# An AdaLN block on one core: where the raw projection weights wait, when they are split, and the modulation in two halves

## What was changed

Raw Wv and Wk now share the buffer of v, where raw Wq and Wv lay, and both are split ahead of the first steps. Raw Wq lies in the buffer of `ga`, so the load of `ga` waits for its low part. The modulation is made in two halves with a semaphore each: the first (shift, scale and gate of the attention) ahead of the first steps, the second behind the first group's transposes. The DMA queue's order becomes: the first half of `wmod`, Wv, Wk, the second half, Wq, and, once the second half of the modulation is made, Wo and the gates. TensorE's wait for the gates ahead of the steps is gone; in its place are waits ahead of the first projection by wq and ahead of the first scores.

```diff
@@ -211,7 +211,7 @@
         U_ODD, U_EVEN = EXTRA[:, 0, :], EXTRA[:, 1, :]
         KTR, S = SCORES[:, :, 0:GT // 2], SCORES[:, :, GT // 2:GT]
         HT = [K, SCORES[:, 1, :]]
-        MODS, GATES = SCORES[:, 0, :], NUM[:, 0, :]
+        MODS, GATES = [NUM[:, 1, :], SCORES[:, 0, :]], NUM[:, 0, :]
         KTR_S = SCORES[:, :, :].rearrange("p h (x t i) -> p h x t i", x=2, t=NCH)
         U = [(U_EVEN, U_ODD)[ch % 2][:, ch // 2 * VW:(ch // 2 + 1) * VW] for ch in range(NCK)]
         def o_bank(u):
@@ -220,7 +220,7 @@
 
 
 
-        wmod_loaded = sem("wmod_loaded"); small_loaded = sem("small_loaded"); w_loaded = [sem(f"w_loaded{i}") for i in range(5)]
+        wmod_loaded = [sem(f"wmod_loaded{i}") for i in range(2)]; small_loaded = sem("small_loaded"); w_loaded = [sem(f"w_loaded{i}") for i in range(5)]
         hi_split = sem("hi_split"); lo_split = sem("lo_split")
         consts_ready = sem("consts_ready"); ones_ready = sem("ones_ready"); fills = sem("fills")
         silu_e = sem("silu_e"); silu_step = sem("silu_step"); silu_ps = sem("silu_ps"); siluT_ready = sem("siluT_ready")
@@ -253,18 +253,19 @@
         qk_flat, qs_flat, res_flat = qk_sb[:, CK:CK + 2 * GT], wide(qs_sb[:, :, :], "a n"), wide(x_res[:, :, :], "c d")
         wmod_part = [[p_flat[:, 0:3 * D], qk_flat[:, 0:3 * D]], [qs_flat[:, 0:3 * D], res_flat[:, 0:3 * D]]]
         W = KT * P_DIM
-        WQ, WV, WK, WO0, WO1 = range(5)
+        WV, WK, WQ, WO0, WO1 = range(5)
 
         def kept(t, raw):
 
             return [(wide(t[:, i * (t.shape[1] // len(raw)):(i + 1) * (t.shape[1] // len(raw)), :], "k n"), r) for i, r in enumerate(raw)]
 
-        big_w = [(w_hi["wq"], w_lo["wq"], [v_flat[:, 0:W]]), (w_hi["wv"], w_lo["wv"], [v_flat[:, W:2 * W]]),
-                 (w_hi["wk"], w_lo["wk"], [p_flat, qk_flat]),
+        ga_flat = wide(ga[:, :, :], "b d")
+        big_w = [(w_hi["wv"], w_lo["wv"], [v_flat[:, 0:W]]), (w_hi["wk"], w_lo["wk"], [v_flat[:, W:2 * W]]),
+                 (w_hi["wq"], w_lo["wq"], [ga_flat]),
                  (wo_hi[:, 0:PT // 2, :], wo_lo[:, 0:PT // 2, :], [res_flat]),
                  (wo_hi[:, PT // 2:, :], wo_lo[:, PT // 2:, :], [qs_flat])]
-        LOADS = [1, 8, 2, 1, 1]
-        SPLIT_AT = {0: (WQ,), 1: (WV,), 3: (WK,), 4: (WO0, WO1)}
+        LOADS = [8, 1, 1, 1, 1]
+        SPLIT_AT = {0: (WQ,), 4: (WO0, WO1)}
         SMALL = 3
         MOD_A = 4
         ROW_STORES = 7
@@ -288,9 +289,11 @@
             sp.dma_start(ba_raw[:, :], ba.partition_broadcast(128)).then_inc(small_loaded, 16)
             sp.dma_start(wa[:, :, :], Wa.rearrange("(k p) n -> p k n", p=128)).then_inc(small_loaded, 16)
             sp.dma_start(x_in[:, :, :], tokens[0]).then_inc(x_loaded, 16)
-            for half in range(2):
+            def load_mods(half):
                 for kt in range(KT):
-                    sp.dma_start(wmod_part[half][kt], wm[:, kt, half * 3 * D:(half + 1) * 3 * D]).then_inc(wmod_loaded, 16)
+                    sp.dma_start(wmod_part[half][kt], wm[:, kt, half * 3 * D:(half + 1) * 3 * D]).then_inc(wmod_loaded[half], 16)
+
+            load_mods(0)
 
             def load_weight(n, src):
                 raws = big_w[n][2]
@@ -299,7 +302,6 @@
                     sp.dma_start(raw.rearrange("p (k n) -> p k n", n=src.shape[1]),
                                  src[i * rows:(i + 1) * rows].rearrange("(k p) n -> p k n", p=128)).then_inc(w_loaded[n], 16)
 
-            load_weight(WQ, Wq)
             wv_heads = Wv.rearrange("(k p) (b q h d) -> k b h p q d", p=128, b=2, q=PAIRS // 2, h=2)
             for kt in range(KT):
                 for half in range(2):
@@ -307,13 +309,16 @@
                         at = kt * P_DIM + (half * 2 + hd) * (P_DIM // 4)
                         sp.dma_start(big_w[WV][2][0][:, at:at + P_DIM // 4].rearrange("p (q d) -> p q d", d=DH),
                                      wv_heads[kt, half, hd]).then_inc(w_loaded[WV], 16)
-            sp.wait_ge(mod_ps, 1)
             load_weight(WK, Wk)
+            load_mods(1)
+            load_weight(WQ, Wq)
+            sp.wait_ge(mod_ps, 2)
             load_weight(WO0, Wo[0:P_DIM // 2])
             load_weight(WO1, Wo[P_DIM // 2:])
             sp.wait_ge(gates_step, 4)
             sp.dma_start(gates_dram.rearrange("s b d -> b s d"), gates).then_inc(gates_stored, 16)
             sp.wait_ge(gates_stored, 16)
+            sp.wait_ge(lo_split, WQ + 1)
             sp.dma_start(ga[:, :, :], gates_dram[0].partition_broadcast(128)).then_inc(ga_loaded, 16)
 
             def store_rows(T, sT):
@@ -454,7 +459,7 @@
                 if u == 7 and exists(T + 2):
                     ln_apply(T + 2, (2, 3))
                 if leads(T) and u == 4:
-                    pool.wait_ge(lo_split, WV + 1)
+                    pool.wait_ge(lo_split, WK + 1)
                     pool.memset(v_sb[:, :, :, DH:VW], 1.0).then_inc(ones_ready, 1)
 
             attention_steps(pool, step)
@@ -470,6 +475,9 @@
                 for part, raw in kept(hi, raws):
                     ins = act.activation(part, raw, ACT.Copy)
                 ins.then_inc(hi_split, 1)
+
+            split_weight(WV)
+            split_weight(WK)
 
             def v_out(T, half, t):
                 act.wait_ge(v_ps, T * 8 + half * NCH + t + 1)
@@ -560,21 +568,24 @@
                                   ident[0:BATCH, 0:BATCH])
             mm.then_inc(silu_ps, 1)
             pe.wait_ge(siluT_ready, 1)
-            pe.wait_ge(wmod_loaded, 16 * 2 * KT)
-            for m, sec in enumerate(SECTION):
-                for kt in range(KT):
-                    col = (m * KT + kt) * BATCH
-                    cols = slice((sec % 3) * D + kt * 128, (sec % 3) * D + (kt + 1) * 128)
-                    for k2 in range(KT):
-                        pe.matmul(MODS[:, col:col + BATCH], wmod_part[sec // 3][k2][:, cols], silu_t[:, k2, :],
-                                  start=(k2 == 0), stop=(k2 == KT - 1))
-            for g in range(2):
+
+            def modulation(half):
+                pe.wait_ge(wmod_loaded[half], 16 * KT)
+                for m, sec in enumerate(SECTION):
+                    if sec // 3 != half:
+                        continue
+                    for kt in range(KT):
+                        col = (m * KT + kt) * BATCH
+                        cols = slice((sec % 3) * D + kt * 128, (sec % 3) * D + (kt + 1) * 128)
+                        for k2 in range(KT):
+                            pe.matmul(MODS[half][:, col:col + BATCH], wmod_part[half][k2][:, cols], silu_t[:, k2, :],
+                                      start=(k2 == 0), stop=(k2 == KT - 1))
                 for k2 in range(KT):
-                    mm = pe.matmul(GATES[0:BATCH, g * D:(g + 1) * D], silu_t[:, k2, :],
-                                   wmod_part[g][k2][:, 2 * D:3 * D], start=(k2 == 0), stop=(k2 == KT - 1))
-            mm.then_inc(mod_ps, 1)
-            pe.wait_ge(mod_ready, 3)
-            pe.wait_ge(gates_step, 3)
+                    mm = pe.matmul(GATES[0:BATCH, half * D:(half + 1) * D], silu_t[:, k2, :],
+                                   wmod_part[half][k2][:, 2 * D:3 * D], start=(k2 == 0), stop=(k2 == KT - 1))
+                mm.then_inc(mod_ps, 1)
+
+            modulation(0)
 
             def three_pass(dst, pairs):
 
@@ -654,7 +665,7 @@
                         pe.wait_ge(h32_ready, T * 2 + 3)
                 after(pe, v_ready, n - 1 if half == 1 and t == 3 else n)
                 if isinstance(T, int) and T == 0 and n == 0:
-                    pe.wait_ge(lo_split, WV + 1)
+                    pe.wait_ge(lo_split, WK + 1)
                 pe.wait_ge(h_lo_ready, T * 2 + 2)
                 for hd in range(2):
                     tok = slice(t * CH + hd * CK, (t + 1) * CH + hd * CK)
@@ -710,6 +721,10 @@
                         pe.wait_ge(lo_split, WK + 1)
                     k_bank_free(T, u)
                     project(Ta, sa, pa, "wk", K, k_ps)
+                    if isinstance(Ta, int) and a == 0:
+                        pe.wait_ge(lo_split, WQ + 1)
+                        q_bank_free(T, 3)
+                        q_bank_free(T, 4)
                     after(pe, q_ready, a)
                     q_bank_free(T, u)
                     project(Ta, sa, pa, "wq", Q, q_ps)
@@ -780,8 +795,13 @@
                 dense_job(T, s, u, 1)
                 if not u:
                     transpose_o()
+                if leads(T) and u == 0:
+                    modulation(1)
                 if exists(Ta):
 
+                    if isinstance(Ta, int) and a == 0:
+                        pe.wait_ge(mod_ready, 4)
+                        pe.wait_ge(gates_step, 4)
                     pe.wait_ge(k_ready, a + 1)
                     pe.wait_ge(q_ready, a + 1)
                     after(pe, kd_ready, a)
@@ -972,11 +992,17 @@
                 ln_stats(0, ch)
             ln_variance(0)
 
-            dve.wait_ge(mod_ps, 1)
```

(15 more changed lines are left out.)

## The program it belongs to

```python
mod = (silu(c) @ wmod).reshape(8, 6, 1, -1)
sa, ca, ga, sb, cb, gb = (mod[:, i] for i in range(6))
ga, gb = ((2 * (g >= 0) - 1) * maximum(abs(g), 0.25) for g in (ga, gb))
h = layernorm(x) * (1 + ca) + sa
q, k, v = elu(h @ Wq) + 1, elu(h @ Wk) + 1, h @ Wv      # 16 heads
a = sigmoid(h @ Wa + ba + 2)
# per head, token by token: S = a S + k v^T; z = a z + k; o = (q S) / (q z + eps)
x = x + ga * (o @ Wo)
h = layernorm(x) * (1 + cb) + sb
x = x + gb * top2_experts(h)
```

## Baseline

| what | value |
|---|---|
| time, median of 3 | 3385.74 us |
| profiled execution's own time | 3387.09 us |
| its span | 3385.4 us |
| busy: PE, DVE, ACT, POOL | 96%, 73%, 54%, 42% |
| PE busy, 0 to 10 / 10 to 20 / 20 to 30 / 30 to 40 us | 0.35 / 9.58 / 2.06 / 5.69 us |
| the 8 loads of Wv, time to issue them | 9.00 us |
| group 1's load of `x_in`, and the load of `ga` ahead of it: issue to landing | 4.9 us (median with group 0's), 4.5 us |
| high part of Wv on ACT, low part on DVE | 1.90 us, 2.40 us |

### Profiler output for the unedited kernel

How to read it: one execution, slowest core, us unless ns; L and a number is a source line. 1 busy time by engine, 2 the same in 40 slices (tenths; PEclk the granted TensorE clock), 3 DMA queues, 4 the chain that set the end, 5 groups by cost and what they waited for, 6 DMA issues and landing times. The chain is left out here.

```text
span 3385.4 us, 129353 instructions
## 1 busy us (share of the span) xinstructions
PE 3242.3 (96%) x51114; PEld 2751.5 (81%) x51114; DVE 2475.3 (73%) x6682; ACT 1815.1 (54%) x4493; POOL 1433.2 (42%) x1117
## 2 busy tenths in 40 slices
PE   6999999999999999999999999999968999999999
PEld 5888888888888888888888888888866877777777
DVE  5777777777777777776777777777647887877886
ACT  4666666666666666666666666666633222222221
POOL 3444445545544444454554444455431222222222
PEclk8999999999999999999999999999988999999999
DMA  4222222222222222222223222222221111111110
GB/s 142 78 78 74 77 78 80 79 75 75 85 86 78 77 80 73 78 78 78 75 80 92 78 76 81 78 78 72 72 67 63 39 38 51 39 39 39 51 38 26
DMA packets 158629, 238.74 MB, mean 71 GB/s; under 512 B 30232, under 2 KB 82504, under 8 KB 157768
## 3 DMA queue, kind: packets, MB, share of 16 engines
q1 hardware_dynamic: 158024, 230.33, 21.7%
HBM read 194.58 MB, written 35.67 MB: 68 GB/s over the span
## 5 line engine op out<-in xcount | busy, mean ns | idle before, releaser
L442 POOL TENSOR_TENSOR qs_sb<-lam_bc,qk_sb 128x512 f32<-128x512 f32 x256 | 531.4, 2076 | 1085.0 <-DVE qk_sb L925 950.6
L546 ACT ACTIVATE kd_sb<-bank_scores,decay 128x64 f32<-128x64 f32 x2048 | 446.1, 329 | 287.5 <-PE bank_scores L800 278.2
L908 DVE SCALAR_TENSOR_TENSOR s_mid<-s_mid,lam_bc,bank_dense 128x65 f32<-128x65 f32 x1536 | 433.8, 282 | 56.7 <-DVE s_mid L908 2.4
L450 POOL TENSOR_TENSOR oT_lo<-oT,oT_hi 128x512 fp32r<-128x512 f32 x256 | 327.6, 1280 | 81.8 <-ACT oT_hi L523 81.6
L505 ACT ACTIVATE qk_sb<-bank 128x512 f32<-128x512 f32 x512 | 316.7, 619 | 54.9 <-PE bank L585 36.9
L507 ACT ACTIVATE qk_sb<-qk_sb 128x512 f32<-128x512 f32 x512 | 323.3, 631 | 16.2
L960 DVE TENSOR_TENSOR p_sb<-bank_scores,decay 128x512 f32<-128x512 f32 x256 | 176.5, 690 | 204.7 <-ACT kd_sb L546 202.9
L583 PE MATMUL bank<-wv_hi,h_hi 128*128 128x256 f32 x1024 | 308.2, 301 | 12.9 <-DVE wv_lo L828 9.5
L931 DVE TENSOR_TENSOR_SCAN decay<-a_bc,eye 128x512 f32<-128x512 f32 x256 | 311.1, 1215 | 2.4 <-DMA a_bc<-rows_dram 2.2
L1286 DVE SCALAR_TENSOR_TENSOR acc<-bank,comb,acc 128x256 f32<-128x256 f32 x512 | 230.2, 476 | 103.1 <-ACT acc L1154 93.6
L800 PE MATMUL bank_scores<-qk_sb 64*64 64x128 f32 x8192 | 287.5, 276 | 9.3 <-ACT oT_hi L523 4.3
(11 more groups left out here) (199 smaller groups left out, 8627.1 us busy)
## 6 DMA issues: line engine op xcount, KB each, us to landing
a_bc<-rows_dram SPq DMA_DIRECT2D x512, 128.0 KB, 3.1
lam_bc<-rows_dram SPq DMA_DIRECT2D x512, 128.0 KB
x_in<-in_L_attn_x_dram SPq DMA_DIRECT2D x32, 512.0 KB, 5.9
x_res<-in_L_attn_x_dram SPq DMA_DIRECT2D x32, 512.0 KB, 4.0
x_dram<-x_res SPq DMA_DIRECT2D x32, 512.0 KB, 2.9
x<-x_dram SPq DMA_DIRECT2D x32, 512.0 KB, 3.3
out_dram<-x SPq DMA_DIRECT2D x32, 512.0 KB, 2.9
ew_raw<-in_L_ffn_expert_W_dram SPq DMA_DIRECT2D x8, 256.0 KB, 5.4
```

Source lines behind the costliest of these rows:

```text
L442: pool.tensor_tensor(qs_sb[:, na, :], lam_bc[na][:, :], q_sb, ALU.mult).then_inc(qs_ready, 1)
L450: pool.tensor_tensor(oT_lo[:, u, :], oT32[:, :], oT_hi[:, u, :].bitcast(F32), ALU.subtract).then_inc(oT_lo_ready, 1)
L546: ins = act.activation(kd_sb[:, t, hd * DH:(hd + 1) * DH], KTR[:, hd, t * CK:(t + 1) * CK], ACT.Copy, scale=decay[:, hd, t, CK - 1:CK])
L908: dve.scalar_tensor_tensor(dst, src, lam_bc[nb][:, (ch + 1) * CK - 1:(ch + 1) * CK], U[ch], ALU.mult, ALU.add).then_inc(state_step, 1)
```

## On the chip

The edit hardly moved the run time (-0.33%).

The changed kernel takes 3374.03 us (median of 8 runs, 3369.23 to 3377.20). The kernel before, timed beside it, takes 3383.72 us (median of 8, 3380.57 to 3389.33). The ratio is 0.9967, 95% interval 0.9958 to 0.9976: about 11 us faster, 8 to 14 by the interval, or 9.7 us between the medians.

A forecast was written before the change was run, and what follows sets the result against it. The prediction took TensorE as busy for nearly all of the span from about 60 us, so only the lead-in counts: 9 to 10 us earlier, part given back, net 3 to 10, most likely 7; 3378.5 us, range 3374.5 to 3383.5.

The forecast's parts named there:

- the low parts of Wv and Wk leave the path: Lead-in: v starts near 25 us, 9 us earlier; the first projection by wk near 35, 10 us earlier.
- part is given back through the load of group 1's tokens: Lead-in: load issued near 31 to 33 us instead of 28.65, delaying VectorE's decay products, ending near 37.5 to 40.
- the halves of the modulation matter: Lead-in: first half from about 8.2 to 13.3 us, second, released by its late load, from about 19.3 to 24.4.
- only the lead-in changes and its shift reaches the end "almost whole": Whole kernel: TensorE is busy nearly throughout from about 60 us, so the lead-in's gain, most likely 7 us, carries through.
- The strongest way to slower: Lead-in: clock falls before the modulation's second half, taking 10 us for 5; time about 3389; chance of slower 0.04.

## Looking back

### Why the prediction was right in most of its mechanism and wrong in its size

**The main cause.** The change made the kernel 9.7 us faster by medians (ratio 0.9967, 0.9958 to 0.9976), and most of it is the lead-in: VectorE's first scan of a decay for the attention moved from 52.64 to 44.11 us, and over five traces the 620th of 51,114 TensorE products came 7.8 us earlier. With Wv and Wk split behind the first h instead of ahead of the first steps the lead-in lost 3.5 of these us and the kernel took 3378.75 us against 3375.34 for the changed one. The other 4.3 us stayed with the rest of the change: Wk loaded before the modulation, an order of the splits other than the old one, and transposes that no longer wait for the gates (18.67 instead of 22.96 us). These were not parted.

**That the low parts of Wv and Wk leave the path** was forecast, with v near 25 and the first projection by wk near 35 us: measured 26.07 and 35.35. The step is right; that the times came so near is in part luck. The loads of Wv were to take 9.00 us to issue and took 6.5, so the high part of Wk was done at 17.8 us and not 19. The normalised tokens were to be ready at 16.5 and were ready at 18.6, since one GpSimd instruction took 2.1 us longer. And the second half of the modulation was to wait for its late load; it followed the transposes at 20.43 us with no idle time, so the transposes held it and not the load.

**That part is given back through the load of group 1's tokens** was forecast, with its issue at 31 to 33, its landing at 36 to 38 and decay products ending between 37.5 and 40: measured 31.24, 36.75 and 38.43. Right, and tested: with that load put ahead of the gates' store the decay products started at 31.82 instead of 37.21 us, some 2 us of that from transposes that happened to start earlier, and the kernel took 3371.49 us for 3375.34, with intervals that overlap.

**That the halves of the modulation matter.** The forecast let the first tokens go ahead of the second half, and saw its late end as the price. With the modulation whole the kernel took 3371.03 us, no slower than the changed one's 3375.34. The halves bought little here, since the normalised tokens were ready only at 18.6 us, and a whole modulation let the transposes start at 19.7. What they are worth where the tokens are ready at 16.5 us was not parted from the other effects.

**That only the lead-in changes and its shift reaches the end "almost whole"** is the step that failed. The forecast took a lead-in shift of 7 us for the whole gain. The shift was 7.8, and 7.3 of it was still there at the 41,200th product, so that far it held; but by the traces 10.5 us had arrived at the 45,200th product and 11.7 at the last. In all three traces of the kernel before, TensorE stops for 1.6 to 1.9 us near 2491 us and for 2.1 to 2.3 near 2345, as instructions are loaded. The first of these is gone in all five traces of the changed kernel and its variants, and 2.0 us with it; the second is gone in three of them. Two idle waits added to the kernel before, which move its later TensorE code by one instruction where the change moves it by two, took both stops away and put the 45,200th product 4.4 us earlier, with a lead-in no shorter. So the change also moved the code, a term that the forecast put at nothing and that no row of the lead-in could show. How much of the timed gain this is stays open: with the two waits alone the ratio is 0.9995, 0.9985 to 1.0005, and a second timing of the changed kernel, 0.9956 to 0.9978, is 7.4 to 14.9 us, which the lead-in's 7.8 alone would satisfy.

**The size of the range.** 3378.5 with a low end of 3374.5 was counted from the first three runs of before, 3384.83 to 3385.99. Over the eight runs timed beside the change it spread from 3380.57 to 3389.33 and the changed kernel from 3369.23 to 3377.20, so a range for a gain of a quarter of a per cent needed this spread on top of the lead-in's 3 to 10 us. Of the 4.5 us between 3378.5 and 3374.03, 2.0 are the base, 3385.74 for 3383.72, and 2.5 the gain, 7.2 for 9.7. From the old base the measured gain would have given 3376.0 us: that the time fell below the range hangs on the base.

**The strongest way to slower** was a clock that falls ahead of the second half of the modulation and makes 10 us of its 5. That half ran from 20.43 to 25.66 us, 5.2 us, but not at full clock. The view prints 1.00 for this stretch only because the list of granted clocks begins at 29.18 us. The half's products are 0.21 us apart, as in the first half and in the kernel before, and the products of v right behind it keep a spacing of 0.21 us that goes with a recorded 0.50 in the kernel before. Where that kernel's list begins with a full clock, at 19.98 us, the last product of its modulation follows at 0.29 us instead of 0.43. So the forecast's 5 us was a price at half clock already, and doubling it was a wrong price. Two more traces of the kernel before show the same spacing up to 40.2 and 38.8 us, where their lists begin: the half clock of the lead-in is no accident of the first trace. What the changed kernel had sooner is the full clock, from 29.18 us; what that gave was not parted from the rest.

### What to carry to other kernels

Weight preparation that no input delays can go ahead of the first data's arrival, when its buffers are free early; but follow every in-order queue behind the piece that moves, here a load of the next tokens that gave back some 3 us. A clock printed as 1.00 ahead of a trace's first clock record is no measurement: compare the spacing of like products with a stretch whose clock is recorded. A change of a few microseconds at the start of a long unrolled program also moves all later code: compare the two traces product by product at several places, and take two or three traces of each kernel before a difference in the middle is put down to the change.

### What the runs showed of the hardware

Several stops of 1 to 2.3 us inside runs of like TensorE products stand at the same product numbers in the three traces of the kernel before, with no semaphore behind them, and a 16 KB instruction load starts 0.1 to 0.8 us ahead of each of the two that were looked at. Two idle waits 2.4 ms earlier, one TensorE instruction more by the trace, moved the load from 0.7 to 4.3 us ahead of the later place, and the stop was gone. The Trainium skill's page "Runtime: NRT & Kernel Launch", section "Instruction fetch mechanics", says that instructions are refilled in blocks of 16 KiB while the engine runs, at a cost that is mostly hidden. The block's size agrees with the trace; this place is one where the cost is not hidden, and 1.6 to 1.9 us showed.

The normalisation of the first tokens on GpSimd (each row: minimum, median and maximum of one instruction in ns) took 6.96 us in the changed kernel, for 4.83 before:
```profile
L392 POOL TENSOR_SCALAR xn<-x_in,mean_var,rstd x4: 1222/1225/3340, 11.7 to 15.3; 128x256 f32<-128x256 f32 x4
```
The fourth began at 15.28 us, as the low part of Wv began on VectorE (15.31, 2.29 us), and took 2.1 us longer than the others. In the run with group 1's tokens loaded early that low part began at 15.44, 0.13 us later, and the four took 4.84 us. The Trainium skill's page "SBUF — State Buffer", section "Who interferes with whom", says that a VectorE instruction with two inputs in SBUF contends with a GpSimd instruction that reads SBUF, through an exclusive lock, and that the order of issue decides who waits. The trace agrees that a small shift in the order decides: 0.13 us made 2.1 us at the transposes (16.54 for 18.67 us). It does not show a full exclusion: with the tokens early the two overlapped by 1.0 us, and VectorE's instruction took only 0.22 us longer (2.51 for 2.29 us). Times on GpSimd are rough in these profiles.
